# A kernel of four graph layers: half of each key block dropped after its first sort, clamped sources as one row, lists from the first key rows, whole-row sort steps

## What was changed

1. After the first seven bitonic levels each block of 128 keys is sorted. One step ("cut") then keeps the smaller 64 of each block, so that everything behind it works on 2048 keys per partition. Keys of dropped targets are the largest; whether any kept target was left out is noted, and then every node takes the fallback.
2. Steps up to the cut run over all 4096 keys with two instructions of 2048 elements each; steps behind it with two of 1024, always over the whole row. The first step of a level compares with the mirrored half (`[::-1]`). Before, the levels inside rows used four instructions of 1024 elements, and steps near turns ran in two parts.
3. A clamped source is no slot any more: its row is loaded once and folded in with a count, together with the node's own row, ahead of the batches. A node has at most 23 slots (32 before), its number of slots counts only the other sources, and equal keys aren't merged.
4. The lists are made from the window that was gathered for finding the starts. The second gather of key rows and the merging are gone. Lists are stored behind the table's rows and come back with a node's own row (48 floats, 24 before).
5. Further rounds run only for nodes whose list overflowed, over the raw edges.

```diff
+BLOCK_BITS = 7
+KEPT_BITS = BLOCK_BITS - 1
+PER = PER_IN >> (BLOCK_BITS - KEPT_BITS)
+CAP = 23
+LISTED = ROW + CAP + 1
-SLOT_CUTS = (0, 2, 3, 4, 5, 6, 7, 8, 9, 10, 12, 14, 20, SLOTS)
+SLOT_CUTS = (0, 2, 3, 4, 5, 6, 7, 8, 9, 10, 12, 14, 18, CAP)
...
 def sort_plan():
-    phases = [("row", [(b, k) for k in range(1, ROWBITS) for b in range(k - 1, -1, -1)], None)]
-    phases.append(("flip", None, 0))
-    phases.append(("row", [(b, None) for b in range(ROWBITS - 1, -1, -1)], None))
+    climb = lambda k: [(k - 1, True)] + [(b, False) for b in range(k - 2, -1, -1)]
+    phases = [("wide", [e for k in range(1, BLOCK_BITS + 1) for e in climb(k)], None)]
+    phases.append(("cut", [(KEPT_BITS, True)], None))
+    phases.append(("row", climb(KEPT_BITS + 1)[1:] + [e for k in range(KEPT_BITS + 2, ROWBITS) for e in climb(k)], None))
+    phases.append(("flip", None, 0))
+    phases.append(("row", climb(ROWBITS), None))
     for k in range(ROWBITS + 1, ALLBITS + 1):
...
-        if not apart(n):
-            unit(n, 0, whole, due(PARTS - 1))
-        for k, cols in enumerate(parts):
-            for m in range(n, end):
-                unit(m, k, cols, due(k) if m == n else 0)
+        unit(n, 0, slice(0, PER_IN if kind == "wide" else PER), due)
...
             def sort(k):
+                if u.kind == "cut" and u.first == 0:
+                    link(v.tensor_reduce(env.left_out[:, :], src[:, 1 << KEPT_BITS::1 << BLOCK_BITS], AX.X, ALU.min))
+                    link(v.tensor_scalar(env.left_out[:, :], env.left_out[:, :], env.tail_i[:, 0:1].bitcast(F32), None, ALU.is_lt))
+                b, mirrored = u.step
+                pairs = lambda t, cols, gap: t[:, cols].rearrange("p (h x l) -> p h x l", x=2, l=gap)[:, :, :, 0:1 << b]
+                sv = pairs(src, slice(0, PER_IN), 1 << BLOCK_BITS) if u.kind == "cut" else pairs(src, u.cols, 1 << b)
+                dv = pairs(dst, u.cols, 1 << b)
+                other = lambda t: t[:, :, 1, ::-1] if mirrored else t[:, :, 1, :]
                 for j in range(u.first, u.last):
-                        ins = v.tensor_tensor(dv(side, up), sv(0, up), sv(1, up), ALU.min if side != up else ALU.max)
+                    v.tensor_tensor((dv[:, :, 0, :], other(dv))[j], sv[:, :, 0, :], other(sv), (ALU.min, ALU.max)[j]).then_inc(sort_step, 1)
...
 # index steps of one half, from the first window of 64 keys
+            link(v.copy_predicated(rows[:, :, 0:w], shift_bit.unsqueeze(2).to_broadcast([P, HALF, w]), env.shifted[:, :, 0:w]))
+        link(v.tensor_tensor(valid, keys, env.node_end[:, tiles].bitcast(F32).unsqueeze(2).to_broadcast([P, HALF, SEEN]), ALU.is_lt))
+        link(v.tensor_scalar(spilled, u, float(CAP), env.spill[:, :], ALU.is_gt, ALU.max))
+        v.tensor_tensor(env.lists[:, tiles, CAP], raw, env.fits[:, tiles], ALU.mult).then_inc(lists_ready, 1)
-        v.tensor_scalar(env.key_row_index[:, tiles], env.key_row_index[:, tiles], 1, None, ALU.add).then_inc(want_keys, 1)
-            link(v.tensor_tensor(moved, word[:, :, 1:SLOTS1], bit, ALU.mult))
...
 # SyncE stores the lists; GpSimd's own-row gather brings 48 floats and waits for them
+                sp.dma_start(env.table_dram[h * HALF * P:(h + 1) * HALF * P, ROW:LISTED].rearrange("(t p) f -> p t f", p=P), env.lists[:, h * HALF:(h + 1) * HALF, :]).then_inc(lists_out[h], 16)
-                    pool.wait_ge(totals_ready, 2 * half + 1)
+                    pool.wait_ge(lists_out[half], 16)
...
 # attend: the own row and the clamped row, ahead of the batches
-            link(v.memset(DEN[:, :, :], 1.0))
-            link(v.tensor_copy(ACC[:, :, :], own[:, :, 0:16]))
+            dve.wait_ge(last_in, 16)
+            link(v.tensor_tensor(last_e[:, :, :], own[:, :, 20:ROW], last_row[:, 16:20].unsqueeze(1).to_broadcast(all_heads), ALU.add))
+            link(v.tensor_tensor(M[:, :, :], own_e[:, :, :], last_e[:, :, :], ALU.max))
+            link(v.tensor_tensor(last_w[:, :, :], last_w[:, :, :], times.to_broadcast(all_heads), ALU.mult))
+            link(v.tensor_tensor(ACC[:, :, :], ACC[:, :, :], last_acc[:, :, :], ALU.add))
...
 # edge_batch
-    link(v.tensor_tensor(w, w, times.unsqueeze(3).to_broadcast(by_slot), ALU.mult))
...
 # rounds per tile: 1, or with an overflow all rows of raw edges
+        link(v.tensor_scalar(env.rounds_f[:, tiles], most, float(SPILLED), float(RAW_ROWS), ALU.is_ge, ALU.mult))
+        link(v.tensor_scalar(env.tile_rounds[:, tiles], env.rounds_f[:, tiles], 1.0, None, ALU.add))
```

More of the change, by code:

```diff
@@ L100, in __init__ @@
         self.room, self.at = room, at
-        places = AT_TILES * SLOTS
-        self.rows = [self.take([AT_TILES, SLOTS, ROW]) for u in range(2)]
+        places = AT_TILES * CAP
+        self.rows = [self.take([AT_TILES, CAP, ROW]) for u in range(2)]
         self.logits, self.weights = self.take([places + AT_TILES, HEADS]), self.take([places + AT_TILES, HEADS])
-        self.penalty = self.take([AT_TILES, SLOTS])
+        self.penalty = self.take([AT_TILES, CAP])
         self.batch_max, self.new_max, self.batch_den = (self.take([AT_TILES, HEADS]) for n in range(3))
@@ L222, in _, with more @@
             pool.wait_ge(turn, 1)
-            pool.wait_ge(counted, 1)
             pool.wait_ge(cleared, 2)
[L226 to L233, removed]
+            def more(t):
+                answer(pool, of_index)
+                for k in range(2):
+                    pool.indirect_dma_start(out=of_keys[:, k, :], out_offset=None, in_=env.raw_edges,
+                                            in_offset=bass.IndirectOffsetOnAxis(ap=of_row[:, k:k + 1].bitcast(U32), axis=0),
+                                            bounds_check=2 * RAW_ROWS - 1, oob_is_err=False).then_inc(of_dma, 16)
+                pool.wait_ge(of_dma, 32)
                 pool.dma_reset(range(of_dma.num, of_dma.num + 1))
@@ L236, in more @@
                 pool.sem_inc(of_keys_in, 1)
[L237 to L250, removed]
+                answer(pool, of_slots)
+                for j in range(SLOTS):
+                    gather_rows(pool, env, of_g[:, j, :], of_slot[:, j:j + 1].bitcast(U32), of_got)
+                pool.wait_ge(of_got, 16 * SLOTS)
                 pool.dma_reset(range(of_got.num, of_got.num + 1))
@@ L290, in link @@
                 dve.wait_ge(step, count[0])
[L292 to L298, removed]
@@ L321, in first @@
             def first(t):
[L323 to L329, removed]
@@ L330, in first @@
-                dve.sem_clear(of_step)
-            def more(t, r, c):
-                link = Chain(dve, of_step, 0, FURTHER_STEPS)
[L335 to L344, removed]
-                link(v.scalar_tensor_tensor(of_slot[:, :], of_pen[:, :], float(NODES), of_slot[:, :], ALU.mult, ALU.add))
+                v.memset(of_row[:, 0:1], -1)
@@ L473, in sort_plan @@
             cur ^= 1
-    whole = slice(0, PER)
-    parts = [slice(k * PER // PARTS, (k + 1) * PER // PARTS) for k in range(PARTS)]
     turning = ("to_column", "to_row")
-    turns = [n for n, step in enumerate(steps) if step[0] in turning]
-    inside = lambda step: step[1] is None or (1 << step[1][0]) * 2 * PARTS <= PER
-    apart = lambda n: turns[0] - 2 <= n and steps[n][0] not in turning and inside(steps[n])
     units, fills, last_of = [], [], {}
@@ L483, in unit @@
         kind, step, bit, at = steps[n]
-        for j in range(1 if step is None else 2 if step[1] is None else 4):
+        for j in range(1 if step is None else 2):
             units.append(Unit(n, k, j, j + 1, kind, step, bit, at, cols, due))
@@ L496, in sort_plan @@
         turned = n > 0 and steps[n - 1][0] in turning
-        due = lambda k: len(fills) - FILLS + (k + 1) * FILLS // PARTS if turned else 0
-        if not apart(n):
-            unit(n, 0, whole, due(PARTS - 1))
-            last_of.update({(n, k): len(units) - 1 for k in range(PARTS)})
-            n += 1
-            continue
-        end = n
-        while end < len(steps) and apart(end):
-            end += 1
-        for k, cols in enumerate(parts):
-            for m in range(n, end):
-                unit(m, k, cols, due(k) if m == n else 0)
@@ L535 @@
     "keys": [(SP, 3.0)], "encode": [(DVE, 2.8)], "fill": [(PE, 0.8), (ACTE, 0.65)], "count": [(PE, 2.0)], "sums": [(PE, 0.5)],
-    "save": [(SP, 2.5)], "first": [(POOL, 6.6)], "ends": [(PE, 0.5)], "got": [(POOL, 5.3)], "most": [(POOL, 1.0)],
+    "save": [(SP, 2.5)], "first": [(POOL, 6.6)], "ends": [(PE, 0.5)], "lists": [(SP, 0.6)], "most": [(POOL, 2.0)],
     "v1": [(PE, 0.9), (ACTE, 0.9)], "v2": [(PE, 3.6), (ACTE, 0.65)], "res": [(SP, 0.6)], "own": [(POOL, 5.3)]}
-LANDS_A = {"load": 3.0, "out": 3.0, "keys": 25.0, "save": 30.0, "first": 2.5, "got": 2.5, "res": 3.0, "own": 2.5}
+LANDS_A = {"load": 3.0, "out": 3.0, "keys": 25.0, "save": 20.0, "first": 2.5, "lists": 6.0, "res": 3.0, "own": 2.5}
 def plan_a():
@@ L610, in plan_a @@
     needs.update(chain("gate1", "gate2", "gate3"))
-    gots = NT // KEYS_AT_ONCE
```

(38 more changed lines are left out.)

443 lines of the change are left out of this document (178 added, 265 removed).

## The computation

```python
x = x + _L0_gnn_ref(...); x = x + _L0_ffn_ref(...); x = x + _L1_gnn_ref(...)
# _L1_ffn_ref: M = 8192 nodes, edge_index = randint((2, 524288), 0, 32768)
h = (x_flat @ W_gat).reshape(M, HEADS, NUM_EXPERTS)          # 4 heads x 4 experts
loops = jnp.arange(M)
src, dst = jnp.concatenate([edge_index[0], loops]), jnp.concatenate([edge_index[1], loops])
e = leaky_relu((h * att_src).sum(-1)[src] + (h * att_dst).sum(-1)[dst], 0.2)
ee = jnp.exp(e - segment_max(e, dst, M)[dst])
alpha = ee / (segment_sum(ee, dst, M)[dst] + 1e-16)
agg = segment_sum(h[src] * alpha[:, :, None], dst, M).reshape(M, 16) + b_gat
scores = layernorm(agg).reshape(M, 4, 4).mean(1)             # then top 2 of 4 experts per node
...
x = x + _L2_gnn_ref(...); x = x + _L2_ffn_ref(...); x = x + _L3_gnn_ref(...); x = x + _L3_ffn_ref(...)
```

## Baseline

| what | value |
|---|---|
| median of 3 runs | 3757.55 us (3756.03 to 3761.73) |
| span of the profiled execution | 3757.3 us |
| PE busy | 2573.4 us (68%) |
| PEld busy | 1854.9 us (49%) |
| DVE busy | 2557.6 us (68%) |
| ACT busy | 1332.3 us (35%) |
| POOL busy | 1521.1 us (40%) |
| GB/s, whole span | 70 |

### Its profile

The page is one execution under the profiler, slowest core; times in us unless marked ns, Lnnn a source line. Parts: engine busy times, 40 slices in busy tenths (PEclk is TensorE's granted clock), DMA queues, the critical chain, the costliest instruction groups (busy, mean ns, idle before and its releaser), DMA issues. The chain is left out here.

```text
span 3757.3 us, 44096 instructions
## 1 busy us (share of the span) xinstructions
PE 2573.4 (68%) x13000; PEld 1854.9 (49%) x13000; DVE 2557.6 (68%) x5518; ACT 1332.3 (35%) x2934; POOL 1521.1 (40%) x1359
## 2 busy tenths in 40 slices
PE   5689898898888888972000034274987888988881
PEld 2355555555545545531000023264876887878781
DVE  5888998899998885776554467756777525575312
ACT  3344444455445544421000011132333545534440
POOL 0010011000000004876377556774172357667476
PEclk9789998899888988886555556587988998989895
DMA  2000000000000005111100021261443566767683
GB/s 103 3 21 22 23 21 15 12 21 18 21 21 21 21 18 71 34 40 20 56 8 8 4 66 40 44 161 34 130 133 80 136 183 180 189 161 194 168 215 95
DMA packets 314167, 264.08 MB, mean 70 GB/s; under 512 B 102347, under 2 KB 247735, under 8 KB 313384
## 3 DMA queue, kind: packets, MB, share of 16 engines
q1 hardware_dynamic: 274824, 212.78, 20.0%
q0 software_dynamic: 39072, 48.21, 6.6%
HBM read 201.31 MB, written 60.82 MB: 70 GB/s over the span
## 5 line engine op out<-in xcount | busy, mean ns | idle before, releaser
L830 POOL TENSOR_TENSOR a_rstd<-a_var,minus_half 128x4 f32<-128x4 f32 x64 | 126.1, 1971 | 1295.2 <-DVE a_var L1364 1287.9
L1458 DVE TENSOR_TENSOR room<-room 128x1024 f32<-128x1024 f32 (+1 forms) x460 | 589.2, 1306 | 20.6 <-ACT room L1230 8.3
L73 POOL DMA_INDIRECT got_room<-table_dram,slot_row x426 | 449.3, 1055 | 173.6 <-issue 173.6
L2027 POOL DMA_INDIRECT c_slots<-sent,c_tokens_of_slots x340 | 350.4, 1031 | 289.6 <-PE bank L2190 204.2
L423 PE MATMUL bank<-ident,room 128*128 128x128 f32 x192 | 36.1, 332 | 595.4 <-DMA room<-in_adj 449.5
L2073 PE MATMUL bank<-c_expert_w,weights_f 128*128 128x128 f32 x2720 | 348.9, 285 | 15.1 <-DVE c_made L2441 11.2
L2261 ACT ACTIVATE weights_f<-bank,c_expert_b 128x256 f32<-128x256 f32 x680 | 278.4, 471 | 217.6 <-PE bank L2073 217.2
L2073 PEld LDWEIGHTS bank<-c_expert_w,weights_f 128*128 128x128 f32 x2720 | 342.2, 202 | 24.3 <-issue 10.2
L2073 PE MATMUL bank<-c_slots_t,c_expert_w 128*128 128x256 f32 x1360 | 344.0, 399 | 3.9 <-ACT weights_f L2261 2.0
L423 PEld LDWEIGHTS bank<-ident,room 128*128 128x128 f32 x192 | 28.3, 173 | 601.6 <-DMA room<-in_adj 450.7
L1462 DVE TENSOR_TENSOR room<-room 128x1024 f32<-128x1024 f32 x264 | 316.0, 1234 | 5.0
(11 more groups left out here) (525 smaller groups left out, 5415.0 us busy)
## 6 DMA issues: line engine op xcount, KB each, us to landing
c_expert_w<-in_weights_c SPq DMA_DIRECT2D x340, 256.0 KB
made<-c_made SPq DMA_DIRECT2D x170, 128.0 KB
results_dram<-a_results SPq DMA_DIRECT2D x64, 256.0 KB, 2.1
room<-results_dram SPq DMA_DIRECT2D x16, 1024.0 KB, 7.7
c_expert_b<-in_f_b SPq DMA_DIRECT2D x170, 64.0 KB
room<-in_adj SPq DMA_DIRECT2D x32, 256.0 KB, 5.6
sent<-c_rows_to_send SPq DMA_DIRECT2D x32, 256.0 KB, 2.3
got_room<-table_dram,slot_row POOLq DMA_INDIRECT x426, 2.5
```

Source lines behind the costliest of these rows:

```text
L73: pool.indirect_dma_start(out=dst, out_offset=None, in_=env.table_dram, in_offset=bass.IndirectOffsetOnAxis(ap=index, axis=0), bounds_chec ...
L830: rstd.did(g_.tensor_tensor(st.rstd[:, :], st.var[:, :], env.minus_half[:, 0:GT], ALU.pow), what, k)
L1458: ins = v.tensor_tensor(dv[:, :, j, :], sv[:, :, 0, :], sv[:, :, 1, :], (ALU.min, ALU.max)[j])
L2027: pool.indirect_dma_start(out=XS[p.r % S_BUFS][:, j, :], out_offset=None, in_=env.sent_dram[p.q], in_offset=bass.IndirectOffsetOnAxis(ap=T ...
```

## Forecast, written ahead of the run

The prediction took TensorE as nearly the bound of the first two layers, then GpSimd's gathers as setting the pace. Its terms summed as 3757 - 160 - 30 - 43 - 20 = 3504 us; it predicted 3500 us, range 3410 to 3585.

## On the chip

Faster: a run takes 6.2% less time than it did.

The kernel after the change takes 3526.02 us (median of 4 runs, 3515.73 to 3536.15) against 3757.14 us before: ratio 0.938, 95% interval 0.9361 to 0.94, 231 us or 6.2% faster. The forecast was 3500 us, range 3410 to 3585. Profiled spans are 3525.5 us and 3757.3 us.

A forecast was written before the change was run, and what follows sets the result against it.

The forecast's parts named there:

- TensorE is nearly the bound of the first phase: First two layers: TensorE is 88% busy during the sort and still only 89% after it, so it nearly sets the pace.
- Of the VectorE time little lies on the path: First two layers: the sort loses 410 us of VectorE, index steps perhaps 100 more, but little of that shortens the kernel.
- TensorE's end: End of TensorE's work in the first two layers: near 1580 us, not 1740.
- The transposes' 65 us: TensorE, first two layers: 224 of 448 transposes go, at 0.29 us each, 65 us.
- The other part: TensorE, first two layers: 92% busy time where it had 88%, another 60 to 90 us.
- the first two stretches: Up to the last own-row gather: index steps finish under TensorE's work, about 40 us of gathers stay; 1780 becomes 1620, minus 160.
- The stretch to the first slot gather: The 60 us up to 1840 us lose the further rounds: minus 30 us.
- `attend`: GpSimd's gather stage: one slot less per tile removes 32 gathers of 204, minus 43 us.
- The last layers: The same 32 gathers fewer later, under the last layers' work: minus 20 us.
- The strongest way to slower: Sort: mirrored and strided whole-row views cost double on VectorE, sort outlasts TensorE's work, 3800 us; slower overall had chance 0.03.

## Afterwards

### Why the prediction was right, and which of its terms were off

**The main cause.** TensorE's work in the first two layers and GpSimd's gathers behind it set the pace, and the change took work from both; no single part carries the gain. It gains 231 us (3757 to 3526) in four places, measured between equal events of the two traces: TensorE's share of the first two layers ends 102 us earlier; 20 us of own-row gathers no longer trail it; 37 us of the stretch between them and the first slot gather went with the further rounds; 46 us of slot gathers went from `attend` and 24 us from the last layers beside it. Putting parts of the change back one at a time prices them: each transpose done twice cost 67 us, one more slot per pair of tiles 65 us, and the sort at full width 76 us in instructions of 1024 elements (162 us in instructions of 2048). Taking the further rounds out of the kernel before gained 43 us. The four (with 76 for the sort) add up to about 250 us, so they cover the gain, though they come from two kernels and need not add exactly. The sort's length touches only the first two places, 122 us, where it lost 417 us of VectorE time.

**"TensorE is nearly the bound of the first phase" was right.** The prediction held that little of the saved VectorE time lies on the path, because TensorE was 88 to 89% busy with the sort running and without it. Doing each of the 224 transposes twice moved TensorE's last matmul of the phase by 66 us; by their own busy and idle time in the traces of before and after, halving them was worth 45 us. So they account for 45 to 66 of the 102 us. Another part was a queue: in the kernel before, 20 row gathers stood ahead of the last rstd (the last group's normalising factor) on GpSimd, and with those moved away TensorE ended 25 us earlier (with no gain in that kernel's time, as the gathers ended no earlier). Between 11 and 32 us are left without a cause of their own.

**"Of the VectorE time little lies on the path" held for TensorE only with short instructions.** With the sort at full width again TensorE's work ended at 1782 us when steps had 2048 elements an instruction (2.29 us) and at 1608 us when they had 1024 (1.22 us), at almost the same VectorE time for the sort (808 and 851 us), against 1628 us with the change. So 363 us more of sort cost TensorE nothing in short pieces, and 320 us more cost it 154 us in long ones. The order of work moved along with the length, and how much of this is length alone is not shown. The prediction never looked at the length; it counted 28 steps of twice 2.29 us as mere load. What the halving bought besides was room: in short pieces at full width the sort ended at 1509 us, its index steps trailed TensorE's work, and the kernel took 3602 us.

That it was no worse points to the shorter index steps, made from the first window of keys, which no run puts back; their share is argued, not shown. From the end of the sort to the end of the index steps lay 344 us before (1415 to 1759) and 191 us after the change (944 to 1135). With the full-width sort in short pieces they were 167 us, and the last own-row gather ended 51 us earlier than in the kernel before, though the sort had ended 94 us later.

The Trainium skill says in its page "Perfetto Trace Analysis", section "Optimizing Scalar/DVE Operations": where these engines aren't saturated but cause bubbles on others, breaking up instructions may let work finish sooner. The two full-width runs agree (113.9 us of TensorE's waits behind one normalising step with long instructions, 37.5 us with short ones). Once the sort was planned behind other work, cutting its 28 full-width steps in two made the kernel 21 us slower, so the gain is not to be had everywhere. The same section's advice to group operations is for a saturated engine; VectorE was 62% busy from 200 to 1400 us after the change, and 82% with the full-width sort in short pieces.

**The term that was mis-sized: TensorE's end.** The prediction put it near 1580 us; it was 1628.4. It took off 65 us for the transposes and 60 to 90 us for a TensorE that is 92% busy instead of 88. That makes 125 to 155 us, yet 160 went into the sum. The transposes' 65 us were count times mean duration, where the row that the prediction used had 74.3 us busy for all 448; what they were worth lies between 45 us by the traces and 66 us by the doubling. The other part brought 36 to 57 us, the queue's 25 among them. From 200 us to its end TensorE was 90% busy, not 92, and its first 200 us, which the prediction left as they were, fell from 121.6 to 107.4 us busy, beside sort steps of 2.29 us and at a granted clock of 0.76 where it had been 0.83. With those steps cut in two it was 135.0 us at 0.85. So the first two stretches together gave 122 us, where the prediction had 160.

**The other terms were slightly too small.** The stretch to the first slot gather gave 37 us for 30. `attend` gave 46 us for 43: 34 gathers went, not 32, at 1.30 us each between starts. The last layers gave 24 us for 20. Putting one slot per pair back cost 65 us, 43 of them between TensorE's two phases and 16 in the last layers. That these errors have opposite signs (38 us too much, 14 too little) is luck: it made the total better than its parts, 3504 by the sum, 3526 measured.

**The strongest way to slower did not occur.** It was that mirrored and strided views cost VectorE double; they took 1223 ns for 1024 elements, as before.

**What the change left unused.** The plan ranked a sort step by when it could start, like other work. With the same instructions, but sort steps taken only where nothing else could start within 2 us, the kernel took 3440.69 us, 85 us less than the change and 8.5% less than before, the best version found. The same idea in the kernel before, with 0.5 us, made it 2.7% slower: its sort ended at 1540 us instead of 1415, and its last own-row gather 106 us later, behind TensorE's end, which had come 58 us earlier. The order was tried at two settings only; where its best lies stays open.

### What to carry to other kernels

In this kernel background work on an engine that others wait for was paid by its order and by the length of its single instructions more than by its total. Give such work the lowest priority that still meets its deadline, and try it in shorter instructions; where it was ranked like other work that gained (8 us for 28 steps), where it was already planned behind it lost 21 us. After a change that shortens such work, plan the order anew: the freed time tends to collect where nobody needs it, and here the second step (85 us) was over a third of the first (231 us). Before taking out a wait, look for what ends the stage next.

### What the hardware showed that I had not expected

- A slot gather costs GpSimd 1.30 us between starts whether rows are moved or not: 34 more gathers that moved no rows made the stretch around `attend` 43 us longer.
- Tests and jumps around code that no tile needs cost 15 us on GpSimd (18.2 us of idle time before the first gather with them, 2.8 us without), though only 8 us of the kernel's time, with intervals that overlap. The code there has four loads of a number into a register, each with a test and a jump, so an estimate from these figures is 3.9 us for one; which part of it takes the time is open.
- TensorE's busy time alone hides chained work: doubling the transposes added 40 us of busy time and 26 us of waits.
- The same matmuls of the first two layers were busy 1469 us at a granted clock of 0.85, where TensorE waited often, and 1369 us at 0.92, where it waited least. Fewer waits and a higher clock went together; which of them led is not separated here.
